# Masks of a top-k attention kernel, turned by transposing DMA in place of TensorE and ScalarE

## The chip, the cores and the metric

One NeuronCore of a Trainium2 chip runs the kernel. Its engines are TensorE (PE; PEld is its weight load), VectorE (DVE), ScalarE (ACT), GpSimd (POOL) and SyncE (SP), which only issues transfers. The metric is the device time of one execution in microseconds (us), as a median of several runs.

## What is computed

A layer norm, then an attention with selected keys and a small feed-forward network, both added to the input. There are 4 batches of 2048 tokens, 256 wide, with 16 heads of 16. Each query attends to the last 128 tokens of its batch (the window) and to 64 of the other 1920, which it selects by an index score. Cut to what matters:

```python
q_idx = x @ wqi.T + bqi
k_idx = x[:, :A] @ wki.T + bki                       # A = 2048 - 128 = 1920
idx_scores = relu(einsum('bse,bae->bsa', q_idx, k_idx))
_, top_idx = top_k(idx_scores, 64)
k_g, v_g = gather(k_assoc, top_idx), gather(v_assoc, top_idx)
scores = concatenate([q . k_g, q . k_work]) * scale  # k_work: the last 128
out = softmax(scores) @ [v_g, v_work] @ wo.T + bo
```

## The kernel before

Nothing is gathered. All 2048 keys are scored for every query, and the 1920 - 64 keys that a query left out get -1e30 added before the exponential. Work is done in 16 chunks of 512 queries, each of 4 tiles of 128 queries.

**Phase one** (16 blocks, k = 0 to 15) normalises, projects q, k, v and the index vectors, and stores them to DRAM. Beside blocks 4 to 15 it already makes the selection for the first tiles ("beside" jobs, in slots numbered eight to a block).

**Phase two** takes the 16 chunks n. A chunk has 64 steps: 4 quads of 4 heads by 16 key tiles of 128 keys. In a step TensorE makes the scores (L1244), adds the masks (L1153, `exclude`; left out in the last key tile, which is the window), and one step later weighs the values (L1192); ScalarE takes the exponentials (L997). Steps 16t to 16t + 15 are also the slot in which VectorE selects for one tile to come (`topk_op`): eight pairs of MAX8 (L260) and MATCH_REPLACE8 (L262), one operation a step, which leave -1 at the 64 selected scores, and at the end of the sixteenth step `left_out` (L266), a 128 queries x 1920 keys bf16 tile with 1 where a key was left out. TensorE needs it with the keys on the partitions, in `masks` (15 key tiles x 512 queries; two buffers, one for the chunk at work and one for the next). So `left_out` is turned, 15 blocks of 128x128 a tile.

Around this there are small jobs that share one PSUM bank, `misc`, one after the other: TensorE fills it, and VectorE or ScalarE empties it (`misc_filled`, `misc_drained`). Their steps are a table written out by `misc_jobs`: norm at steps 0, 1, 3, 4 (L1167), turn at 7, 9 (L1173), proj at 12, 14 (L1181) finish the chunk before; sixteen window jobs (L1124, emptied by VectorE, L1015) from step 15 on and the shift job at step 51 (L1159) bound the scores of the next chunk. In the kernel before, two mask jobs a tile stand in this table, at steps 6 and 13 of each sixteen: TensorE turns 8 and then 7 blocks (L233), and ScalarE copies them to `masks` (L249). The index scores of a tile to come are a pair of products at steps 5 and 11 of each sixteen (L1142), which do not use `misc`.

In chunk n the masks are turned for tiles 4n + 4 to 4n + 7, while VectorE selects for tiles 4n + 5 to 4n + 8. SyncE's program for a chunk, in its order: load the residual to `y` (L897); once the chunk before is wholly done, load the queries of the next chunk in six transfers, each waiting for the last (L211); the index queries of four tiles (L198), behind waits on TensorE; after the first of them the result of the chunk before is stored (L915); at last, behind the shift job, twelve small transfers that bring the shift rows to the queries (L880), for which TensorE waits at the start of the next chunk. All transfers of SyncE are issued in program order, and a wait of one holds all behind it.

Of the kernel before, what the change touches and what calls it, by code (L numbers as in the profile page):

```python
# [10 lines left out]
P = 128  # L11
# [65 lines left out]
def misc_jobs():  # L77

    at = {}
    for i in range(TILES):  # L80
        at[i + (i > 1)] = ("norm", i)
    at[7], at[9] = ("turn", 0), ("turn", 1)
    at[12], at[14] = ("proj", 0), ("proj", 1)
    for t in range(TILES):
        for i, r in enumerate((6, 13)):
            at[WINDOW_STEPS * t + r] = ("mask", (t, i))
    free = [s for s in range(WINDOW_STEPS - 1, 3 * WINDOW_STEPS) if s not in at and s % WINDOW_STEPS not in PAIR_STEPS]
    for i in range(TILES * QUADS):
        at[free[i]] = ("window", (i // QUADS, i % QUADS))
    at[3 * WINDOW_STEPS + 3] = ("shift", 0)  # L90
    return at
# [2 lines left out]
INDEX_LEAD, TOPK_LEAD, MASK_LEAD = 6, 5, 4  # L94
INDEX_PIECES = 4
PIECE = ASSOC // INDEX_PIECES
MASK_SPLIT = (0, 8, ASSOC_TILES)
PRO_JOBS = INDEX_LEAD * INDEX_PIECES + MASK_LEAD * 2 + TILES * QUADS + 1


def needed(n, kind, arg):

    if kind in ("norm", "turn", "proj"):
        return n > 0
    if kind == "mask":
        return TILES * n + arg[0] + MASK_LEAD < TOKENS // P
    return n + 1 < CHUNKS


# [34 lines left out]

SELECT_JOBS = INDEX_LEAD * INDEX_PIECES + MASK_LEAD * 2


def pro_job(kind, g, i=0):  # L150

    if kind == "index":
        return 4 * g + i if g < 2 else 8 + 6 * (g - 2) + 2 + i
    if kind == "mask":
        return 8 + 6 * g + i
    return SELECT_JOBS + (4 * g + i if kind == "window" else TILES * QUADS)


# [8 lines left out]
class Selection:  # L167


    def __init__(self, nc, ctx, index_qk, ident_b):  # L170
        f32, bf16 = mybir.dt.float32, mybir.dt.bfloat16

        def sb(name, shape, dt=f32):
            return ctx.enter_context(nc.sbuf_tensor(name, shape, dt))

        def sem(name):
            return ctx.enter_context(nc.semaphore(name))

# [12 lines left out]
        self.index_q_loaded = [sem(f"index_q_loaded{p}") for p in range(2)]  # L191
        self.index_k_loaded = sem("index_k_loaded")
        self.misc_filled, self.misc_drained = sem("misc_filled"), sem("misc_drained")
        self.topk_step, self.topk_done = sem("topk_step"), sem("topk_done")

    def load_index_q(self, sp, tile, p):
        for half in range(2):
# [26 lines left out]
        self.nc.tensor.matmul(self.misc[:, 0:PIECE], self.index_q[p][rows, :], self.index_k[rows, at:at + PIECE],  # L224
                         start=True, stop=True).then_inc(self.misc_filled, 1)

    def fill_mask(self, pe, count, tile, i):

        pe.wait_ge(self.misc_drained, count)
        pe.wait_ge(self.topk_done, tile + 1)  # L230
        lo, hi = MASK_SPLIT[i], MASK_SPLIT[i + 1]
        for a in range(lo, hi):
            tr = self.nc.tensor.transpose(self.misc[:, :].bitcast(mybir.dt.bfloat16)[:, (a - lo) * P:(a - lo + 1) * P],  # L233
                                     self.left_out[:, a * P:(a + 1) * P], self.ident_b[:, :])
        tr.then_inc(self.misc_filled, 1)

    def drain_index(self, act, count, tile, p, i):

        act.wait_ge(self.misc_filled, count + 1)
# [2 lines left out]
        self.nc.scalar.activation(self.index_scores[p][:, i * PIECE:(i + 1) * PIECE], self.misc[:, 0:PIECE], mybir.ActivationFunctionType.Relu)\  # L242
            .then_inc(self.misc_drained, 1)

    def drain_mask(self, act, count, masks_u, t, i):

        act.wait_ge(self.misc_filled, count + 1)
        lo, hi = MASK_SPLIT[i], MASK_SPLIT[i + 1]
        self.nc.scalar.copy(masks_u[:, lo:hi, t * P:(t + 1) * P],  # L249
                       self.misc[:, :].bitcast(mybir.dt.bfloat16)[:, 0:(hi - lo) * P].rearrange("p (a s) -> p a s", s=P)).then_inc(self.misc_drained, 1)  # L250

    def topk_op(self, dve, tile, p, r, scored_by=None):

        if r < 2 * (TOPK // 8):
            if r == 0:
                dve.wait_ge(*scored_by)
            else:
                dve.wait_ge(self.topk_step, 2 * (TOPK // 8) * tile + r)
            if r % 2 == 0:
                self.nc.vector.max(self.top8[:, :], self.index_scores[p][:, :]).then_inc(self.topk_step, 1)  # L260
            else:
                self.nc.vector.match_replace(self.index_scores[p][:, :], self.top8[:, :], self.index_scores[p][:, :], -1.0)\  # L262
                    .then_inc(self.topk_step, 1)
        else:
            dve.wait_ge(self.topk_step, 2 * (TOPK // 8) * (tile + 1))
            self.nc.vector.tensor_scalar(self.left_out[:, :], self.index_scores[p][:, :], 0.0, None, mybir.AluOpType.is_ge)\  # L266
                .then_inc(self.topk_done, 1)

# [29 lines left out]
def phase_one(nc, select, x_rows, wq, bq, wk, bk, wv, bv, wo, bo, wqi, bqi, wki, bki, Win, bin_, W1, b1, W2, b2,  # L298
# [19 lines left out]
    with ExitStack() as ctx:  # L318
# [69 lines left out]

        BESIDE_JOBS = {4 * g + i: ("index", g, i) for g in range(2) for i in range(INDEX_PIECES)}
        for g in range(MASK_LEAD):  # L390
            for i in range(2):
                BESIDE_JOBS[4 + OPS * (g + 1) + 4 + i] = ("mask", g, i)
            for i in range(INDEX_PIECES):
                BESIDE_JOBS[4 + OPS * (g + 1) + 6 + i] = ("index", g + 2, i)

# [19 lines left out]
        def _(sp):  # L415
# [12 lines left out]
            def block_of(k, m, u):  # L428
# [7 lines left out]
                for g in range(2, INDEX_LEAD + 1):  # L436
                    if k == {2: 5, 3: 5, 4: 8, 5: 10, 6: 13}[g]:
                        sp.wait_ge(select.misc_filled, pro_job("index", g - 2, 3) + 1)
                        select.load_index_q(sp, g, g % 2)

                sp.wait_ge(res_ready, k + 1)
                sp.wait_ge(xn_ready, k + 1)
                after = (k + 2) % CHUNKS
# [60 lines left out]
        def _(act):  # L504
# [22 lines left out]
            def beside(k, point):  # L527

                if slot(k, point) in BESIDE_JOBS:
                    kind, g, i = BESIDE_JOBS[slot(k, point)]  # L530
                    if kind == "index":
                        select.drain_index(act, pro_job(kind, g, i), g, g % 2, i)
                    else:
                        select.drain_mask(act, pro_job(kind, g, i), select.first_masks, g, i)

            def block_of(k, m, u):
                for c in range(CC):
# [45 lines left out]
        def _(dve):  # L583
# [62 lines left out]
            def beside(k, point):  # L646

                if 0 <= slot(k, point) - 4 < TOPK_LEAD * OPS:
                    g, r = divmod(slot(k, point) - 4, OPS)
                    if r == OPS - 1 and g > 0:  # L650
                        dve.wait_ge(select.misc_filled, pro_job("mask", g - 1, 1) + 1)
                    select.topk_op(dve, g, g % 2, r, (select.misc_drained, pro_job("index", g, 3) + 1))

            def block_of(k, m, u):
# [51 lines left out]
        def _(pe):  # L706
# [24 lines left out]
            def beside(k, point):  # L731

                if slot(k, point) in BESIDE_JOBS:
                    kind, g, i = BESIDE_JOBS[slot(k, point)]
                    if kind == "index":
                        select.fill_index(pe, pro_job(kind, g, i), g, g % 2, i, 1)
                    else:
                        select.fill_mask(pe, pro_job(kind, g, i), g, i)

            def block_of(k, m, u):  # L740
                pe.wait_ge(xn_ready, k + 1)
# [70 lines left out]
def phase_two(nc, select, q_parts, k_parts, values, index_qk, residual, out_rows,  # L812
# [8 lines left out]
    with ExitStack() as ctx:  # L821
# [54 lines left out]
        def _(sp):  # L876
# [9 lines left out]
            for m in range(CHUNKS // 2):  # L886
                for u in range(2):
# [13 lines left out]
                        select.load_queries(sp, q_parts, queries[1 - u], q_loaded[1 - u], n + 1)  # L901
                    for t in range(TILES):

                        tile = TILES * n + t + INDEX_LEAD + 1
                        if tile < TOKENS // P:
                            if t > 0:
# [56 lines left out]
        def _(act):  # L963
# [23 lines left out]
            for m in range(CHUNKS // 2):  # L987
                for u in range(2):
                    n = 2 * m + u
                    for s in range(STEPS):  # L990
# [8 lines left out]
                                                 .rearrange("p (a s) -> p a s", a=2), ACT.Exp).then_inc(exps_done, 1)  # L999
                        if s % KEY_TILES == 0 and s > 0:  # L1000
                            save_outs(n, s // KEY_TILES - 1)
                        if s in JOBS[n]:
                            pos, kind, arg = JOBS[n][s]
                            if kind == "mask":
                                select.drain_mask(act, jobs_before(n) + pos, masks[1 - u], *arg)
                        if pair_at(n, s):
                            drain_pair(n, *pair_at(n, s))
                    save_outs(n, QUADS - 1)
# [2 lines left out]
        def _(dve):  # L1011
# [51 lines left out]
            for m in range(CHUNKS // 2):  # L1063
                for u in range(2):
# [13 lines left out]
                    for s in range(STEPS):  # L1078
# [26 lines left out]
                        select.topk_op(dve, tile, p, r, scored_by)  # L1105
                        if r == WINDOW_STEPS - 1:

                            dve.wait_ge(misc_filled, jobs_before(n) + job_position(n, "mask", (t, 1)) + 1)
                            select.topk_op(dve, tile, p, r + 1)
            last = jobs_before(CHUNKS)  # L1110
            for q in range(QUADS):
# [7 lines left out]
        def _(pe):  # L1119
# [85 lines left out]
            for m in range(CHUNKS // 2):  # L1205
                for u in range(2):
                    n = 2 * m + u

                    pe.wait_ge(misc_drained, jobs_before(n))
                    pe.wait_ge(shift_loaded[u], 16 * SHIFT_LOADS * (m + 1))  # L1210
                    with pe.If(use_all != 0):
                        for q in range(QUADS):
                            pe.wait_ge(keys_loaded[q], 16 * QUAD_LOADS * (n // (CHUNKS // BATCH) + 1))
# [18 lines left out]
                    for s in range(STEPS):  # L1232
# [18 lines left out]
                        if s in JOBS[n]:  # L1251
                            pos, kind, arg = JOBS[n][s]
                            count = jobs_before(n) + pos
                            if kind == "mask":
                                select.fill_mask(pe, count, TILES * n + arg[0] + MASK_LEAD, arg[1])
                            elif kind == "window":
                                if arg == (0, 0):
                                    pe.wait_ge(q_loaded[1 - u], 16 * len(PAIRS) * (m + u + 1))
                                    pe.wait_ge(window_loaded, 16 * len(PAIRS) * ((n + 1) // (CHUNKS // BATCH) + 1))
# [50 lines left out]
```

## Time and profile before

| | |
|---|---|
| median of 3 runs (lowest, highest) | 3259.45 us (3257.5, 3260.03) |
| profiled execution, its span | 3267.49 us, 3265.3 us |
| granted TensorE clock, mean | 0.977 of full speed |
| busy share: PE, DVE, ACT, POOL | 94%, 83%, 75%, 11% |
| chain that ended last: PE, DVE, ACT, DMA | 64%, 10%, 8%, 0% |

A busy share is the part of the span in which an engine has an instruction in work. TensorE's instructions are pipelined, so its share is no measure of its peak. The chain of work that ended last is followed back from the last instruction, at each step to what released it. In rows of the timeline the columns are start, duration, engine, line, operation and tiles, with the idle time before it and its releaser in brackets.

### The profile page before, as it was taken

How to read it: one execution, taken by the hardware profiler on the slowest of the kernel's cores; microseconds unless marked ns; L12 is line 12 of the kernel's file. 1: busy time of each engine (PE TensorE's matmuls, PEld its weight loads, DVE VectorE, ACT ScalarE, POOL GpSimd, SP SyncE). 2: the span in 40 equal slices, each digit the busy share in tenths (PEclk: the TensorE clock that was granted, in tenths of full speed). 3: DMA queues.
4: the chain of work that ended last, by engine and by line, in shares of the span. 5: the costliest groups of instructions: out<-in, count | busy, mean ns of one | idle time of the engine just before them, and what ended most of it. 6: DMA issues, size and time to landing. Idle time of an engine off the chain costs nothing.

```text
span 3265.3 us, 97048 instructions
## 1 busy us (share of the span) xinstructions
PE 3061.3 (94%) x44346; PEld 1172.9 (36%) x44346; DVE 2701.0 (83%) x2541; ACT 2446.6 (75%) x2735; POOL 346.3 (11%) x491
## 2 busy tenths in 40 slices
PE   6788885999999999999999999999999999999998
PEld 3344441333333333333333333333333333333333
DVE  3399875899999999989898989899999999999400
ACT  3455552887878787878787878788887878787886
POOL 2333345000000011000000111000001110000000
PEclk8899996999999999999999999999999999999999
DMA  3643349010110223110101131101011321000000
GB/s 115 133 126 122 121 128 125 4 30 10 26 25 20 44 45 63 23 30 11 30 22 41 41 64 32 37 4 29 22 30 40 64 48 30 14 20 19 9 15 8
DMA packets 158334, 148.58 MB, mean 46 GB/s; under 512 B 53331, under 2 KB 147542, under 8 KB 157910
## 3 DMA queue, kind: packets, MB, share of 16 engines
q1 hardware_dynamic: 139766, 104.24, 12.7%
q0 software_dynamic: 16256, 37.64, 6.6%
q8 instruction: 359, 5.88, 0.8%
q14 instruction: 65, 0.53, 0.1%
q10 hardware_dynamic: 1888, 0.28, 0.1%
HBM read 86.26 MB, written 55.05 MB: 43 GB/s over the span
## 4 chain that ended last, share of the span: by engine, by line
PE 64%; DVE 10%; ACT 8%; issue 3%; DMA 0%; SPq 0%; DVEq 0%
PE outs L1192 23%; PE scores L1244 21%; PE scores L1153 9%; ACT probs L997 5%; PE scores L1142 4%; DVE top L260 3%; DVE index_scores L262 3%; DVE maxima L1015 2%; ACT masks L249 2%; PE misc L1181 2%; PE misc L1124 2%; PE misc L1167 1%; DVE left_out L266 1%; PE misc L233 1%; PE misc L1173 1%
## 5 line engine op out<-in xcount | busy, mean ns | idle before, releaser
L997 ACT ACTIVATE probs<-scores 128x1024 f32<-128x1024 f32 x2048 | 1981.6, 1022 | 529.7 <-PE scores L1153 502.5
L260 DVE MAX8 top<-index_scores 128x8 f32<-128x1920 f32 x512 | 1103.9, 2156 | 10.1 <-issue 0.9
L1244 PE MATMUL scores<-queries,keys 99*32 99x512 bf16 x16384 | 1081.7, 380 | 32.3 <-DMA queries<-shift_parts 20.7
L1192 PE MATMUL outs<-probs,v_sb 128*17 128x512 f32 x8192 | 1081.4, 600 | 25.6 <-ACT probs L997 18.7
L262 DVE MATCH_REPLACE8 index_scores<-top,index_scores 128x1920 f32<-128x1920 f32 x512 | 1096.8, 2142 | 0.0
L1244 PEld LDWEIGHTS scores<-queries,keys 99*32 99x32 bf16 x16384 | 470.2, 96 | 884.2 <-issue 591.2
L1153 PE MATMUL scores<-masks,exclude_diag 32*32 32x512 bf16 x15360 | 418.8, 386 | 0.0
L1153 PEld LDWEIGHTS scores<-masks,exclude_diag 32*32 32x32 bf16 x15360 | 132.3, 88 | 409.9 <-issue 409.9
L1192 PEld LDWEIGHTS outs<-probs,v_sb 128*17 128x17 f32 x8192 | 136.7, 95 | 289.0 <-issue 149.2
L1015 DVE TENSOR_REDUCE maxima<-misc 128x4 f32<-128x512 f32 x256 | 174.2, 680 | 59.9 <-PE misc L1124 59.6
L1034 DVE RECIPROCAL inverse<-misc 128x16 f32<-128x16 f32 x64 | 15.9, 249 | 194.4 <-PE misc L1167 194.4
L942 POOL DMA_DIRECT2D v_sb<-values x208 | 111.5, 538 | 353.1 <-DMA v_sb<-values 290.7
L1124 PE MATMUL misc<-window_keys,queries 96*128 96x128 bf16 x1024 | 104.9, 227 | 39.5 <-DVE maxima L1015 26.4
L1142 PE MATMUL scores<-index_k,index_q 64*128 64x480 f32 x464 | 125.7, 619 | 0.0
L249 ACT COPY masks<-misc 128x1024 bf16<-128x1024 bf16 (+1 forms) x128 | 123.7, 966 | 0.6 <-PE misc L233 0.6
L759 PE MATMUL bank<-xnT,wT 128*128 128x512 f32 x256 | 120.6, 619 | 0.0
L937 POOL DMA_DIRECT2D keys<-k_parts x96 | 50.5, 528 | 630.9 <-PE outs L1192 355.5
L979 ACT ACTIVATE index_scores<-scores 128x960 f32<-128x960 f32 x116 | 113.4, 978 | 0.0
L203 POOL DMA_DIRECT2D index_k<-index_qk x8 | 4.3, 541 | 1009.9 <-PE scores L1142 1002.1
L1124 PEld LDWEIGHTS misc<-window_keys,queries 96*128 96x128 bf16 x1024 | 59.6, 99 | 112.3 <-DVE maxima L1015 60.7
L561 ACT ACTIVATE hidden<-sT,b_c,w_c 128x512 f32<-128x512 f32 x128 | 97.5, 820 | 0.0
L662 DVE SCALAR_TENSOR_TENSOR rest<-bank,bq_c,parts 128x512 f32<-128x512 f32 x32 | 23.9, 746 | 84.5 <-ACT squares L555 84.4
(107 smaller groups left out, 1606.3 us busy)
## 6 DMA issues: line engine op xcount, KB each, us to landing
queries<-q_parts SPq DMA_DIRECT2D x96, 256.0 KB, 4.1
keys<-k_parts POOLq DMA_DIRECT2D x96, 256.0 KB, 4.8
q_parts<-parts SPq DMA_DIRECT2D x32, 384.0 KB, 2.7
k_parts<-parts SPq DMA_DIRECT2D x32, 384.0 KB, 2.7
x_in<-in_L_attn_x_dram SPq DMA_DIRECT2D x18, 512.0 KB, 3.8
values<-v_out SPq DMA_DIRECT2D x16, 544.0 KB, 5.3
residual<-res SPq DMA_DIRECT2D x16, 512.0 KB, 2.9
y<-residual SPq DMA_DIRECT2D x16, 512.0 KB, 3.9
```

Source lines behind the costliest of these rows:

```text
L249: self.nc.scalar.copy(masks_u[:, lo:hi, t * P:(t + 1) * P], self.misc[:, :].bitcast(mybir.dt.bfloat16)[:, 0:(hi - lo) * P].rearrange("p (a ...
L260: self.nc.vector.max(self.top8[:, :], self.index_scores[p][:, :]).then_inc(self.topk_step, 1)
L262: self.nc.vector.match_replace(self.index_scores[p][:, :], self.top8[:, :], self.index_scores[p][:, :], -1.0)\
L759: mm = nc.tensor.matmul(out_bank(f"{name}{o}")[:, :], wT[:, i, c, o * P:(o + 1) * P], xnT[:, c], start=c == 0, stop=c == CC - 1)
L979: nc.scalar.activation(select.index_scores[p][:, :].rearrange("p (a c) -> p a c", a=2)[:, :, i * PIECE:(i + 1) * PIECE], scores[:, buf * 2 ...
L997: nc.scalar.activation(probs[s % 2][:, 2 * h:2 * h + 2], scores[:, buf * 2 * CHUNK:(buf + 1) * 2 * CHUNK] .rearrange("p (a s) -> p a s", a ...
L1015: nc.vector.reduce_max(maxima[:, t, 4 * q:4 * q + 4], misc[:, :].rearrange("p (h w) -> p h w", h=4), AX.X)\
L1124: mm = nc.tensor.matmul(misc[:, j * WINDOW:(j + 1) * WINDOW], queries[u][0:STACK, 4 * q + j, t * P:(t + 1) * P], window_keys[0:STACK, 4 * ...
L1142: mm = nc.tensor.matmul(score_bank(turn, half)[:, 0:PIECE], select.index_q[p][rows, :], select.index_k[rows, i * PIECE:(i + 1) * PIECE], s ...
L1153: mm = nc.tensor.matmul(score_bank(turns_before(n, s) + j // 2, j % 2)[to, :], exclude_diag[at, at], masks[u][at, tile, :], start=False, s ...
L1192: mm = nc.tensor.matmul(outs[32 * j:32 * j + V_COLS, :], v_sb[:, q, j, kt * V_COLS:(kt + 1) * V_COLS], probs[s % 2][:, j], start=kt == 0, ...
L1244: mm = nc.tensor.matmul(score_bank(turn, j)[c * BLOCK:(c + 1) * BLOCK, :], keys[0:ROWS, head, at:at + BLOCK], queries[u][0:ROWS, head, :], ...
```

## The change

TensorE's transposes of `left_out` and ScalarE's copies of them are gone. In their place SyncE issues, for each tile, fifteen DMA transfers of 128x128 bf16 from `left_out` to `masks` that transpose on the way (`turn_mask`). VectorE, before it writes the next `left_out`, waits for all fifteen transfers of the tile before (semaphore `masks_turned`), and TensorE waits for the sixty of a chunk before it starts it. The mask jobs leave the table of `misc`, and the window jobs, which take the free steps, move up. The two kernels' line numbers differ.

```diff
 def misc_jobs():
-    for t in range(TILES):
-        for i, r in enumerate((6, 13)):
-            at[WINDOW_STEPS * t + r] = ("mask", (t, i))
...
-    def drain_mask(self, act, count, masks_u, t, i):
...
+    def turn_mask(self, sp, tile, masks_u):
+
+        sp.wait_ge(self.topk_done, tile + 1)
+        at = tile % TILES * P
+        for a in range(ASSOC_TILES):
+            sp.dma_start(masks_u[:, a, at:at + P], self.left_out[:, a * P:(a + 1) * P], transpose=True)\
+                .then_inc(self.masks_turned, 16)
...
             dve.wait_ge(self.topk_step, 2 * (TOPK // 8) * (tile + 1))
+            if tile > 0:
+                dve.wait_ge(self.masks_turned, 16 * ASSOC_TILES * tile)
             self.nc.vector.tensor_scalar(self.left_out[:, :], ...
...  phase one, SyncE, block k
+                if k in (7, 9, 11, 13):
+                    select.turn_mask(sp, (k - 7) // 2, select.first_masks)
                 sp.wait_ge(res_ready, k + 1)
...  phase two, SyncE, chunk n
                     for t in range(TILES):
+                        tile = TILES * n + t + MASK_LEAD
+                        if tile < TOKENS // P:
+                            if t == 0:
+                                sp.wait_ge(scored, turns_before(n, 0))
+                            select.turn_mask(sp, tile, masks[1 - u])
                         tile = TILES * n + t + INDEX_LEAD + 1
...  phase two, ScalarE, step s
-                            if kind == "mask":
-                                select.drain_mask(act, jobs_before(n) + pos, masks[1 - u], *arg)
...  phase two, VectorE
-                            dve.wait_ge(misc_filled, jobs_before(n) + job_position(n, "mask", (t, 1)) + 1)
...  phase two, TensorE, start of a chunk
+                    pe.wait_ge(select.masks_turned, 16 * ASSOC_TILES * TILES * (n + 1))
...  phase two, TensorE, step s
-                            if kind == "mask":
-                                select.fill_mask(pe, count, TILES * n + arg[0] + MASK_LEAD, arg[1])
```

SyncE's transfers in one chunk of phase two, before (`queries<-q_parts` are the six loads, `queries<-shift_parts` the shift rows):

```order
L897 DMA y<-residual 128x4x256
L211 DMA queries<-q_parts 16x16x512 x6
L198 DMA index_q<-index_qk 64x128 x2
L915 DMA out_dram<-y 128x4x256
L198 DMA index_q<-index_qk 64x128 x6
L880 DMA queries<-shift_parts 1x16x128 x12
```

And now:

```order
L875 DMA y<-residual 128x4x256
L204 DMA queries<-q_parts 16x16x512 x6
L233 DMA_TRANSPOSE masks<-left_out 128x128 x15
L191 DMA index_q<-index_qk 64x128 x2
L898 DMA out_dram<-y 128x4x256
L233 DMA_TRANSPOSE masks<-left_out 128x128 x15
L191 DMA index_q<-index_qk 64x128 x2
L233 DMA_TRANSPOSE masks<-left_out 128x128 x15
L191 DMA index_q<-index_qk 64x128 x2
L233 DMA_TRANSPOSE masks<-left_out 128x128 x15
L191 DMA index_q<-index_qk 64x128 x2
L858 DMA queries<-shift_parts 1x16x128 x12
```

Sixty transposing transfers stand in the chunk, fifteen of them between the loads of the queries and the first index queries, fifteen ahead of the last index queries and the shift rows.

TensorE at the thirteenth and fourteenth step of a sixteen in phase two, before (`scores<-queries,keys` opens a step):

```order
L1244 MATMUL scores<-queries,keys 32x512 x16
L1153 MATMUL scores<-masks,exclude_diag 32x512 x16
L1192 MATMUL outs<-probs,v_sb 17x512 x4
L1244 MATMUL scores<-queries,keys 32x512 x16
L1153 MATMUL scores<-masks,exclude_diag 32x512 x16
L233 MATMUL misc<-ident_b,left_out 128x128 x7
L1192 MATMUL outs<-probs,v_sb 17x512 x4
```

And now:

```order
L1223 MATMUL scores<-queries,keys 32x512 x16
L1131 MATMUL scores<-masks,exclude_diag 32x512 x16
L1170 MATMUL outs<-probs,v_sb 17x512 x4
L1223 MATMUL scores<-queries,keys 32x512 x16
L1131 MATMUL scores<-masks,exclude_diag 32x512 x16
L1170 MATMUL outs<-probs,v_sb 17x512 x4
```

Seven transposes are gone from between the masks' products and the values.

## Rows read from the trace of the kernel before

**Rows 1.** The page: span, and each engine's busy time, share and instructions.
```profile
span 3265.3 us, 97048 instructions
PE 3061.3 (94%) x44346; PEld 1172.9 (36%) x44346; DVE 2701.0 (83%) x2541; ACT 2446.6 (75%) x2735; POOL 346.3 (11%) x491
```

**Rows 2.** One chunk: length, busy PE, PEld, DVE, ACT, POOL, clock, DMA share, GB/s.
```profile
1389.85:1559.98 170.13, 166.70 (x2702) 61.11 (x2698) 158.51 (x132) 139.10 (x148) 0.00 (x0) 1.00 0.09 20
```

**Rows 3.** TensorE's timeline: masks' jobs at steps 22 and 29, window jobs behind them.
```profile
1453.05 0.43 PE L1153 MATMUL scores<-masks,exclude_diag 32*32 32x512 bf16 x16
1453.42 0.62 PE L233 MATMUL misc<-ident_b,left_out 128*128 128x128 bf16 x8
1453.97 1.05 PE L1192 MATMUL outs<-probs,v_sb 128*17 128x512 f32 x8
...
1455.82 0.43 PE L1153 MATMUL scores<-masks,exclude_diag 32*32 32x512 bf16 x16
1456.43 0.40 PE L1124 MATMUL misc<-window_keys,queries 96*128 96x128 bf16 x4 [0.18 <-ACT masks L249]
...
1472.37 0.56 PE L233 MATMUL misc<-ident_b,left_out 128*128 128x128 bf16 x7
1472.86 1.05 PE L1192 MATMUL outs<-probs,v_sb 128*17 128x512 f32 x8
...
1483.11 0.40 PE L1124 MATMUL misc<-window_keys,queries 96*128 96x128 bf16 x4 [0.50 <-DVE maxima L1015]
```

**Rows 4.** Groups by line: busy us, mean ns, idle before and its releaser.
```profile
L249 ACT COPY masks<-misc 128x1024 bf16<-128x1024 bf16 (+1 forms) x128 | 123.7, 966 | 0.6 <-PE misc L233 0.6
```

**Rows 5.** VectorE's timeline in the same chunk: its waits, and `left_out`.
```profile
1391.65 0.26 DVE L1034 RECIPROCAL inverse<-misc 128x16 f32<-128x16 f32 x1 [2.81 <-PE misc L1167]
...
1410.59 0.69 DVE L1044 COPY heads_out<-misc 128x512 f32<-128x512 f32 x1 [1.34 <-PE misc L1173]
...
1425.17 0.69 DVE L1051 TENSOR_TENSOR y<-misc,y 128x512 f32<-128x512 f32 x1 [2.30 <-PE misc L1181]
...
1432.22 0.69 DVE L1051 TENSOR_TENSOR y<-misc,y 128x512 f32<-128x512 f32 x1 [2.03 <-PE misc L1181]
...
1437.80 1.16 DVE L266 TENSOR_SCALAR left_out<-index_scores 128x1920 bf16<-128x1920 f32 x1
...
1475.71 0.69 DVE L1015 TENSOR_REDUCE maxima<-misc 128x4 f32<-128x512 f32 x1 [0.43 <-PE misc L1124]
...
1519.57 1.16 DVE L266 TENSOR_SCALAR left_out<-index_scores 128x1920 bf16<-128x1920 f32 x1
...
1527.69 0.28 DVE L1020 TENSOR_SCALAR shift_parts<-misc 64x128 bf16<-64x128 f32 x1 [0.44 <-PE misc L1159]
```

**Rows 6.** SyncE's timeline in the same chunk and at the next one's start.
```profile
1389.85 21.66 SPq L211 DMA_DIRECT2D queries<-q_parts  x6
1411.55 1.50 SPq L198 DMA_DIRECT2D index_q<-index_qk  x2
...
1528.89 8.41 SPq L880 DMA_DIRECT2D queries<-shift_parts  x12
...
1559.98 0.33 SPq L211 DMA_DIRECT2D queries<-q_parts  x1
```

**Rows 7.** DMA: SyncE's queue, and issues with KB and median us to landing.
```profile
q1 hardware_dynamic: 139766, 104.24, 12.7%
...
index_q<-index_qk SPq DMA_DIRECT2D x128, 32.0 KB, 2.6
queries<-shift_parts SPq DMA_DIRECT2D x192, 4.0 KB, 1.7
```

**Rows 8.** SyncE's timeline in phase one: `x_in` at blocks 6, 7 and 8.
```profile
212.91 0.37 SPq L444 DMA_DIRECT2D x_in<-in_L_attn_x_dram  x1
...
239.59 0.37 SPq L444 DMA_DIRECT2D x_in<-in_L_attn_x_dram  x1
...
267.98 0.38 SPq L444 DMA_DIRECT2D x_in<-in_L_attn_x_dram  x1
```

More of the change, by code:

```diff
@@ L96 @@
 PIECE = ASSOC // INDEX_PIECES
-MASK_SPLIT = (0, 8, ASSOC_TILES)
-PRO_JOBS = INDEX_LEAD * INDEX_PIECES + MASK_LEAD * 2 + TILES * QUADS + 1
+PRO_JOBS = INDEX_LEAD * INDEX_PIECES + TILES * QUADS + 1
 def needed(n, kind, arg):
@@ L104, in needed @@
         return n > 0
-    if kind == "mask":
-        return TILES * n + arg[0] + MASK_LEAD < TOKENS // P
     return n + 1 < CHUNKS
@@ L142, in stand @@
     engine.sem_inc(passed, 1)
-SELECT_JOBS = INDEX_LEAD * INDEX_PIECES + MASK_LEAD * 2
+SELECT_JOBS = INDEX_LEAD * INDEX_PIECES
 def pro_job(kind, g, i=0):
     if kind == "index":
-        return 4 * g + i if g < 2 else 8 + 6 * (g - 2) + 2 + i
-    if kind == "mask":
-        return 8 + 6 * g + i
+        return INDEX_PIECES * g + i
     return SELECT_JOBS + (4 * g + i if kind == "window" else TILES * QUADS)
@@ L194, in __init__ @@
         self.topk_step, self.topk_done = sem("topk_step"), sem("topk_done")
+        self.masks_turned = sem("masks_turned")
     def load_index_q(self, sp, tile, p):
@@ L225, in fill_index @@
                          start=True, stop=True).then_inc(self.misc_filled, 1)
[L227 to L235, printed above, removed]
     def drain_index(self, act, count, tile, p, i):
@@ L243, in drain_index @@
             .then_inc(self.misc_drained, 1)
-    def drain_mask(self, act, count, masks_u, t, i):
[L247 to L250, printed above, removed]
+    def turn_mask(self, sp, tile, masks_u):
[4 more added lines that the diff above has]
+                .then_inc(self.masks_turned, 16)
     def topk_op(self, dve, tile, p, r, scored_by=None):
@@ L390, in phase_one @@
         for g in range(MASK_LEAD):
-            for i in range(2):
-                BESIDE_JOBS[4 + OPS * (g + 1) + 4 + i] = ("mask", g, i)
             for i in range(INDEX_PIECES):
@@ L530, in beside @@
                     kind, g, i = BESIDE_JOBS[slot(k, point)]
[L531 to L534, printed above, removed]
+                    select.drain_index(act, pro_job(kind, g, i), g, g % 2, i)
             def block_of(k, m, u):
@@ L649, in beside @@
                     g, r = divmod(slot(k, point) - 4, OPS)
-                    if r == OPS - 1 and g > 0:
-                        dve.wait_ge(select.misc_filled, pro_job("mask", g - 1, 1) + 1)
                     select.topk_op(dve, g, g % 2, r, (select.misc_drained, pro_job("index", g, 3) + 1))
@@ L734, in beside @@
                     kind, g, i = BESIDE_JOBS[slot(k, point)]
[L735 to L738, printed above, removed]
+                    select.fill_index(pe, pro_job(kind, g, i), g, g % 2, i, 1)
             def block_of(k, m, u):
@@ L1001, in _ @@
                             save_outs(n, s // KEY_TILES - 1)
-                        if s in JOBS[n]:
-                            pos, kind, arg = JOBS[n][s]
-                            if kind == "mask":
-                                select.drain_mask(act, jobs_before(n) + pos, masks[1 - u], *arg)
                         if pair_at(n, s):
@@ L1253, in _ @@
                             count = jobs_before(n) + pos
-                            if kind == "mask":
-                                select.fill_mask(pe, count, TILES * n + arg[0] + MASK_LEAD, arg[1])
-                            elif kind == "window":
+                            if kind == "window":
                                 if arg == (0, 0):
```

## The prediction

> **What bounds the kernel now.** First the page: TensorE is busy for 94% of the span and VectorE for 83% [rows 1]. A whole-span share hides the stages, so next the windows of one chunk of phase two, cut where SyncE starts to load the next queries (the start of a chunk, since that waits for the chunk before): 170.13 us from 1389.85 to 1559.98, TensorE busy for 166.70 at full clock, VectorE for 158.51, ScalarE for 139.10, the DMA engines for 0.09 of their time [rows 2, 6]. So TensorE sets the pace, VectorE is close behind it, ScalarE has 31 us to spare and the DMA engines nearly everything. Then VectorE's timeline for where it waits: 2.81 us at step 0, 1.34 at step 9's turn, 2.30 and 2.03 at steps 12 and 14, 0.43 at a window, 0.44 at the shift job, every one for a TensorE job in `misc` [rows 5]. That is 9.35 of its 11.6 idle us. The other way TensorE waits for VectorE only where windows follow each other: 0.50 us at step 33, behind a `left_out` [rows 3]. The selection of a tile is thus a second chain a few us behind the first, and what the change gives TensorE it can keep only while VectorE has those waits to give.
>
> **What it removes.** A mask job of eight blocks holds TensorE from 1453.42 to 1453.97, 0.55 us, one of seven from 1472.37 to 1472.86, 0.49 [rows 3]. Eight a chunk: 4 x 1.04 = 4.16. The next job in `misc` must wait for ScalarE's copy: the window job at 1456.43 begins 0.61 us after its masks' product, where the mask job at 1453.42 began 0.37 after its own, so 0.24 more [rows 3]. Such a job follows at four of the eight places (steps 7, 14, 23, 30); 4 x 0.21 = 0.85, with 0.24 as the upper case. Together 5.0 us a chunk. The copies on ScalarE, 128 at 966 ns [rows 4], are 7.7 us a chunk of an engine with 31 idle; I give them nothing beyond that.
>
> Can VectorE follow? Between its wait at step 14 and the one at the next step 0 it has 0.43 + 0.44 + 2.81 = 3.68 us of waits [rows 5], and TensorE loses six mask jobs there, 6 x 0.52 + 2 x 0.21 = 3.55. It just fits, and over the whole chunk 9.35 against 5.0. The window jobs move up into steps 22 and 29 and end two steps earlier: they cost VectorE the same, and TensorE no longer meets the 0.50 us wait at step 33, a possible extra of up to 1 us. I take 5.0 a chunk, from 4.0 (VectorE takes one back) to 6.0. Masks are turned in chunks 0 to 14: 15 x 5.0 = 75.
>
> In phase one four tiles are turned. The block with the first two mask jobs took 267.98 - 239.59 = 28.39 us, the one before it 26.68 [rows 8], and four index jobs are in the difference too; I take 1 us a tile, 4 in all.
>
> **What it adds.** Sixty transfers a chunk on SyncE and two waits. The trace shows no transposing transfer, so its pace x (us from one to the next, fifteen in a row with no wait between) is bounded by the nearest rows. The same 32 KB, as `index_q`, issue two in 1.50 us, 0.75 each; the twelve 4 KB ones take 8.41, 0.70 each [rows 6, 7]. That is the lower end. If each had to land before the next went, x would be the 2.6 us from issue to landing of the 32 KB ones [rows 7]. Far above lies a transfer cut into its 2-byte elements: SyncE's queue took 0.127 x 16 x 3265.3 us for 139,766 packets, 47.5 ns each, so 16,384 packets on 16 engines are 48.6 us [rows 1, 7]. Nothing in the code waits between two of the fifteen, and in bytes and partitions they are most like the `index_q` transfers, so I take x near that row, 0.75, and allow it to be twice that.
>
> What x must stay under, by the places where the new waits stand:
>
> First tile of a chunk. SyncE reaches `turn_mask` only after six loads of queries, at 1411.55, 21.7 us into the chunk, though `left_out` was ready before it. Behind it stands VectorE's next `left_out`, at 1437.80 [rows 5, 6], 1.5 earlier with step 6's and 13's gain: 24.8 us. 15x + 1.7 for the last landing (that of the small transfers [rows 7]) fits while x is below 1.54. What is held when it doesn't: VectorE's queue, so the window job it should empty at step 16, so TensorE.
>
> Second and third tile. From one `left_out` to the next, at least 37 us; fits below 2.3.
>
> Fourth tile. `left_out` is written at 1519.57 + 1.16 = 1520.73, the next chunk starts at 1559.98, some 1.2 earlier with this stretch's gain: 38.1 us [rows 5, 6]. In it must go 15x, the index queries (1.50), the shift rows now queued behind them (8.41) and their landing (1.7): 15x + 11.6, which fits below 1.77. What is held here is TensorE's first product of the chunk. That is the step by which moving the work to SyncE also moves its old transfers: their cover was that SyncE had nothing to do.
>
> At x = 0.75 the needs are 13 us of 24.8 and 23 of 38.1: the added work is hidden and costs 0. At twice that, 24.2 and 34.1, still hidden. In phase one fifteen transfers at 1.5 stand ahead of `x_in` and the stores, 22.5 us, in blocks of 27 to 28 us whose loads are used a block later: 0.
>
> The Trainium skill, "Vector Engine: DVE Perf Modes", § The three transpose paths and its rules, puts a 128x128 bf16 transpose at 390 ns on TensorE and 1309 ns in DMA, and says to use TensorE where PSUM will do. The row here has 0.55 us for eight in TensorE's pipeline, far under the page's price for one; its DMA figure as x would be 19.6 + 1.7 = 21.3 us of 24.8, so the sum stays the same with a thinner margin.
>
> **The sum.** 75 + 4 = 79 us off the profiled execution's 3267.49 us (span 3265.3, 2.2 around it). The median is 0.99754 of that execution, so 3188.5 becomes 3181. With 4.0 and 6.0 a chunk, 3200 and 3165.
>
> **Rivals.** (A) *The transfers run one after the other, and SyncE's queue becomes the bound: slower.* At x = 2.6 a tile's fifteen are 39 us. First tile: 39 + 1.7 - 24.8 = 15.9 late. Third: about 3. Fourth: 39 + 11.6 - 38.1 = 12.5. Together 31.4, less 5.0: +26 a chunk, +396 in fifteen; in phase one 39 us against blocks of 28.4 may cost 11 each, 42 more: near 3690. The point where it decides: the lateness 15x - 23.1 and 15x - 26.5 together reach 5.0 at x = 1.82. For it: even the 4 KB transfers take 1.7 us to land [rows 7], so most of a small transfer's time is not its bytes, and transposing may add to it. Against it: issues 0.70 apart with landings of 1.7 us show that transfers on this queue do overlap [rows 6, 7]. Chance 0.29, of which 0.03 is the case of elements, which would multiply the time. "DMA: Bandwidth & Descriptors" in the Trainium skill (§ Rules for kernel authors) says that under 64 KB one pays mostly overhead, which speaks for this rival.
>
> (B) *VectorE becomes the bound.* It has 3.68 us of waits after step 14, some tenths of which are no true slack, since TensorE's next norm job waits for the one before. If everything TensorE gains after step 14 stays with VectorE but half, the chunk gains 1.5 + 1.8 = 3.3, 50 in all: 3205 to 3210; if x is near 1.6 as well, up to 3250. Faster still. Chance 0.13.
>
> (C) *No change*: x between about 1.75 and 1.9, where lateness eats the gain: 3255 to 3265. Chance 0.06.
>
> (D) *The change does not do what it says*, TensorE's step being set by ScalarE. The products follow the mask job at once when it ends [rows 3], and ScalarE is idle for 31 us of the chunk [rows 2]; what chance it has I leave inside (B).
>
> **How the numbers follow.** The forecast (x below 1.55, 4 to 6 us a chunk) has 0.52; with (B) faster is 0.65, same (within 0.2%, about 6.5 us, which is what a measurement of this kernel can tell from nothing) 0.06, slower 0.29. The likeliest case by itself has 3160 to 3205. To hold 8 in 10 the range must go into (A): up to x = 2.27, where the lateness is 18.4 and the chunk 13.4 us longer, 3259 + 201 = 3460; above it I leave 0.17, below 3160 0.03.
>
> **What would show it.** In the profile after: DMA_TRANSPOSE issues spaced by x; no idle time of VectorE before a `left_out` that ends with a DMA of `masks`; the first product of a chunk not waiting for `queries<-shift_parts` or `masks`; chunk starts 165 us apart; VectorE's wait at step 0 down from 2.81 to near nothing, its waits at steps 12 and 14 still there. Wrong if spacing is above 1.8, seen first as a wait of VectorE at the first `left_out` of a chunk.

## Result: 0.4% faster, where 2.4% was forecast

| | before | changed |
|---|---|---|
| median of 15 runs, us | 3258.59 | 3247.83 |
| lowest, highest | 3254.07, 3264.67 | 3233.06, 3266.71 |
| profiled execution, span | 3267.49, 3265.3 | 3266.71, 3264.5 |

The ratio is 0.9963, with a 95% interval of 0.9946 to 0.9979: 10.8 us gained of the 78 forecast, inside the stated range and on the stated side, but far from the stated size. The runs of the changed kernel are spread over 34 us, those of the one before over 11. The profiled execution of the changed kernel is the longest of its fifteen, so its trace shows the loss somewhat larger than the median does.

The page of the changed kernel: the rows that answer to [rows 1], TensorE's granted clock in 40 slices, and SyncE's queue [rows 7]:

```profile
span 3264.5 us, 95847 instructions
PE 3001.5 (92%) x43386; PEld 1121.0 (34%) x43386; DVE 2697.2 (83%) x2541; ACT 2342.0 (72%) x2607; POOL 349.3 (11%) x491
PEclk8899987999999999899999998999999998999999
q1 hardware_dynamic: 293366, 135.82, 18.4%
```

TensorE and ScalarE have lost 60 and 105 us of work and the span has not moved. TensorE now idles instead. Two chunks side by side show where; the columns are those of [rows 2]. First an ordinary chunk and then chunk 4 of the changed kernel:

```profile
1393.69:1558.13 164.44, 162.16 (x2642) 57.74 (x2638) 156.82 (x131) 132.61 (x140) 0.00 (x0) 1.00 0.15 32
1195.21:1393.69 198.48, 165.58 (x2641) 58.02 (x2637) 159.70 (x134) 132.70 (x140) 22.97 (x43) 0.92 0.28 49
```

And chunk 4 of the kernel before, in which GpSimd also worked:

```profile
1218.69:1389.85 171.16, 166.88 (x2702) 61.02 (x2697) 158.50 (x132) 139.11 (x148) 20.04 (x39) 1.00 0.25 44
```

The ordinary chunk is 164.44 us long against 170.13 [rows 2]: 5.7 gained. Chunk 4 is 198.48 against 171.16: 27.3 lost. The starts of the chunks, read off the first query load of each, give the whole account (profiled executions, changed minus before, us):

| stretch | difference |
|---|---|
| up to the first query load of phase two | -7.8 |
| chunk 0 | +2.7 |
| chunks 1 to 3, 5 to 7, 9 to 11, 13 | -58.4 |
| chunks 4, 8, 12 | +27.3, +20.5, +23.4 |
| from the start of chunk 14 | -8.6 |

Chunks 4, 8 and 12 are the first of a new batch. In each TensorE stands once for a long time. Its waits, longest kinds first (us in total, times, longest), in the changed kernel:

```profile
PE scores L1223 <- issue: 68.3, 6, 26.0
PE misc L1102 <- DVE maxima L994: 38.7, 30, 10.2
```

and the first of these kinds in the kernel before, of which 7.1 us stand at the start of phase two and 3.0 at the place that follows (0.85 and 2.19):

```profile
PE scores L1244 <- issue: 11.5, 6, 4.0
```

The place in chunk 4, on TensorE's timeline:

```profile
1352.07 1.90 PE L1223 MATMUL scores<-queries,keys 99*32 99x512 bf16 x16 [25.97 <-issue]
1353.90 0.65 PE L1131 MATMUL scores<-masks,exclude_diag 32*32 32x512 bf16 x16
1354.48 1.85 PE L1170 MATMUL outs<-probs,v_sb 128*17 128x512 f32 x8
1356.16 1.04 PE L1223 MATMUL scores<-queries,keys 99*32 99x512 bf16 x16
```

The profile names no releaser ("issue"), but the program does: this is step 48, where TensorE waits for `keys_loaded[3]`, the keys and values of the last quad. GpSimd loads them, 76 transfers for a batch, 19 for each of the four quads, and within a quad each is issued only when the one before has landed. They begin when the batch before has used its first quad (chunk 3, after step 15). The first and last of them in the kernel before:

```profile
1096.92 0.86 POOL L937 DMA_DIRECT2D keys<-k_parts  x1 [118.51 <-PE outs L1192]
1346.53 0.56 POOL L942 DMA_DIRECT2D v_sb<-values  x1 [2.46 <-DMA v_sb<-values]
```

in whose TensorE the matching place is

```profile
1348.56 1.05 PE L1244 MATMUL scores<-queries,keys 99*32 99x512 bf16 x16 [0.85 <-issue]
```

and in the changed kernel:

```profile
1077.64 0.78 POOL L920 DMA_DIRECT2D keys<-k_parts  x1 [118.98 <-PE outs L1170]
...
1350.03 0.56 POOL L925 DMA_DIRECT2D v_sb<-values  x1 [1.73 <-DMA v_sb<-values]
```

TensorE's product follows the last issue by 2.0 us wherever it waits for it. From its first issue to its last the chain took 249.6, 252.1 and 247.4 us before, and 272.4, 268.3 and 267.2 now. Before, it ended just as TensorE came to need it: a second bound, hidden by a tie. Of the 34.0 us by which chunk 4 is longer than the ordinary chunk, 26.0 are this wait and 1.5 the like one at step 32; 3.4 are TensorE's busy time, 165.58 instead of 162.16 at the lower clock.

### The profile page after: what moved, and what is told of

Read it like the earlier page. It is cut to its first block, busy times and chain, and to the rows that moved or that the text cites. A ratio compares the mean times of both kernels' runs of the same rounds, so it can differ in the third digit from the quotient of the medians.

```text
span 3264.5 us, 95847 instructions
## 1 busy us (share of the span) xinstructions
PE 3001.5 (92%) x43386; PEld 1121.0 (34%) x43386; DVE 2697.2 (83%) x2541; ACT 2342.0 (72%) x2607; POOL 349.3 (11%) x491
## 3 DMA queue, kind: packets, MB, share of 16 engines
q1 hardware_dynamic: 293366, 135.82, 18.4%
## 4 chain that ended last, share of the span: by engine, by line
PE 69%; DVE 5%; issue 4%; SPq 3%; DMA 2%; ACT 2%; DVEq 0%
PE outs L1170 27%; PE scores L1223 24%; PE scores L1131 10%; PE scores L1120 3%; SPq L233 3%; PE misc L1102 2%; ACT probs L980 2%; DVE top L244 2%; PE misc L1159 2%; DVE index_scores L246 1%; DMA queries<-q_parts 1%; DVE maxima L994 1%; PE misc L1145 1%; DVE left_out L252 1%; DMA masks<-left_out 1%
## 5 line engine op out<-in xcount | busy, mean ns | idle before, releaser
L1223 PE MATMUL scores<-queries,keys 99*32 99x512 bf16 x16384 | 1086.9, 381 | 89.4 <-issue 68.3
L252 DVE TENSOR_SCALAR left_out<-index_scores 128x1920 bf16<-128x1920 f32 x64 | 74.2, 1160 | 23.0 <-DMA masks<-left_out 21.1
```

Source lines behind the costliest of these rows:

```text
L1223: mm = nc.tensor.matmul(score_bank(turn, j)[c * BLOCK:(c + 1) * BLOCK, :], keys[0:ROWS, head, at:at + BLOCK], queries[u][0:ROWS, head, :], ...
```

## What of the forecast is seen in the profile

The transfers, with KB where the page has it and the median us to landing, as in [rows 7]:

```profile
keys<-k_parts POOLq DMA_DIRECT2D x96, 256.0 KB, 5.6
masks<-left_out SPq DMA_TRANSPOSE x960, 2.4
```

and before, `keys` landed in

```profile
keys<-k_parts POOLq DMA_DIRECT2D x96, 256.0 KB, 4.8
```

SyncE in the ordinary chunk, to be read beside [rows 6]:

```profile
1393.69 21.29 SPq L204 DMA_DIRECT2D queries<-q_parts  x6
1415.09 21.54 SPq L233 DMA_TRANSPOSE masks<-left_out  x15
...
1521.86 21.36 SPq L233 DMA_TRANSPOSE masks<-left_out  x15
1543.26 1.24 SPq L191 DMA_DIRECT2D index_q<-index_qk  x2
1544.55 8.35 SPq L858 DMA_DIRECT2D queries<-shift_parts  x12
```

Fifteen take 21.5 us, so x is 1.43. VectorE's waits in this chunk and at the next step 0, beside the first four of [rows 5]:

```profile
1395.49 0.26 DVE L1013 RECIPROCAL inverse<-misc 128x16 f32<-128x16 f32 x1 [1.82 <-PE misc L1145]
...
1413.63 0.69 DVE L1023 COPY heads_out<-misc 128x512 f32<-128x512 f32 x1 [0.54 <-PE misc L1151]
...
1428.22 0.69 DVE L1030 TENSOR_TENSOR y<-misc,y 128x512 f32<-128x512 f32 x1 [2.30 <-PE misc L1159]
...
1434.57 0.69 DVE L1030 TENSOR_TENSOR y<-misc,y 128x512 f32<-128x512 f32 x1 [1.33 <-PE misc L1159]
...
1559.92 0.26 DVE L1013 RECIPROCAL inverse<-misc 128x16 f32<-128x16 f32 x1 [0.47 <-PE misc L1145]
```

VectorE has given its slack: 0.47 us is left at the next step 0, where 2.81 was [rows 5], and none at the windows. And where the transfers met other traffic, VectorE did wait for them, once in chunk 0 and once in each of chunks 4, 8 and 12. The first `left_out` of chunk 0:

```profile
581.88 1.16 DVE L252 TENSOR_SCALAR left_out<-index_scores 128x1920 bf16<-128x1920 f32 x1 [10.25 <-DMA masks<-left_out]
```

## Experiments

Each median is over all runs of its experiment. Ratios are to the kernel before, run beside it on the same chip. Waits and chains are those of the one profiled execution.

**Without the turning.** The two waits, of VectorE and of TensorE, are shortened to match.

```diff
 def turn_mask(self, sp, tile, masks_u):
+        if tile >= 2 * TILES:
+            return
         sp.wait_ge(self.topk_done, tile + 1)
...
```

> The changed kernel with the masks turned for the first eight tiles only; later chunks use those masks again, so the turning, its transfers and its two waits are left out from chunk 1 on. Theory A (transfers for the masks slow GpSimd's serial chain of key and value loads, for which TensorE waits at step 48 of chunks 4, 8 and 12): the chain goes back from 267 to 272 us to about 249, TensorE's waits there fall from 26.0, 20.9 and 18.5 us to about 9 each (the part that comes from TensorE being early), and the time is about 3200 us. Rival B (the three waits are only TensorE arriving early at loads that take what they always took): they stay near 20 us, and the time is about 3235. Chunks without a batch change stay at 164.4 us in both.

Measured: 3186.83 us (3183.3 to 3196.76, 4 runs), ratio 0.9792 [0.9772, 0.9812]. The waits at step 48 are 2.8, 7.5 and 4.2 us:

```profile
PE scores L1225 <- issue: 14.5, 3, 7.5
```

The chain takes 242.8, 247.4 and 244.2 us, and its `keys` loads land in 4.8 us again. Chunks without a batch change still take 164.4. So B has at most 14.5 of the 65.4 us that these waits are in the changed kernel's trace (25.97 + 20.94 + 18.52); the other 51 come from the transfers. The run also gives a lower bound for what the removed work was worth: 72 us in the median, with 14.5 of waits still in it, where 78 were forecast.

**The kernel before, plus transfers.** The turning beside it is of a constant, to a scratch tile.

```diff
+    def turn_mask(self, sp, tile):
+        sp.wait_ge(self.topk_done, tile + 1)
+        ...
+        for a in range(ASSOC_TILES):
+            if a > 0 and a % 2 == 0:
+                sp.wait_ge(self.masks_turned, 16 * (ASSOC_TILES * tile + a))
+            sp.dma_start(self.beside_masks[:, a % 2, :], self.ident_b[:, :], transpose=True)\
+                .then_inc(self.masks_turned, 16)
...
```

> The kernel before, with all its mask jobs on TensorE and ScalarE, and beside them fifteen transposing transfers a tile on SyncE of a constant 128x128 tile into a scratch tile that nobody reads (issued in pairs, since the scratch tile has two places). Theory A: ordinary chunks stay at 170.1 us, the chain of key and value loads grows from 250 to near 268 us, and TensorE, not early here, waits some 18 us at step 48 of chunks 4, 8 and 12: about 3313 us. Rival B: no such wait, about 3259.

Measured: 3358.62 us (3352.3 to 3368.58, 4 runs), ratio 1.0319 [1.0297, 1.0342]: 100 us slower, twice the forecast, and in the main not by my mechanism. Two in flight at a time, fifteen take SyncE 28 us and not 21.5, and SyncE's own transfers behind them gave way first:

```profile
1032.59 27.83 SPq L262 DMA_TRANSPOSE beside_masks<-ident_b  x15
1060.46 1.23 SPq L200 DMA_DIRECT2D index_q<-index_qk  x2
1061.74 8.08 SPq L895 DMA_DIRECT2D queries<-shift_parts  x12
```

```profile
PE scores L1262 <- DMA queries<-shift_parts: 53.9, 12, 20.6
PE scores L1262 <- issue: 20.0, 8, 5.8
```

Of the 53.9 us, 20.6 stand at the start of phase two, as in every kernel here; the other 33 are the start of a chunk waiting for the shift rows, the prediction's fourth-tile condition (x below 1.77) met from the wrong side at 27.83 / 15 = 1.86. Twenty-eight us of work ahead of a queue's old transfers is thus too much here. These waits are a third of the 100 us. In the profiled execution phase two's first query load is 10.5 us later than before and chunk 0 is 5.3 longer, and after the stops TensorE works longer at a lower clock (chunk 4: busy for 171.24 us instead of 166.88, granted clock 0.98 instead of 1.00); what is left is not taken apart. As a measure of the load chain the run is confounded: TensorE was itself late, and the chains of 260.6, 251.2 and 261.6 us made it wait at step 48 only 1.2 and 5.8 us.

**All of GpSimd's loads let go, in both kernels.**

```diff
-                    if b > 0 and n > 0:
-                        pool.wait_ge(keys_loaded[q], landed + 16 * n)
                     pool.dma_start(dst, src).then_inc(keys_loaded[q], 16)
...
-                    if b > 0:
-                        pool.wait_ge(keys_loaded[q], landed + 16 * (len(PAIRS) + i))
```

> The changed kernel with GpSimd's key and value loads issued without waiting for one another (their order and number are the same). Theory A: the chain of 267 to 272 us shrinks to well under 240, TensorE's three waits at step 48 are gone, and the time is 3248 - 65 = about 3183 us; chunks 4, 8 and 12 take the 164.4 us of the others but for what the now denser loads cost VectorE at the first left_out of a chunk (4 us each so far). If the loads are held by something else than their own waits (rival: GpSimd's issue or the queue), the waits stay and so does 3248.

> The kernel before with the same edit of GpSimd's loads. Theory A: TensorE waited there only 1 to 5 us, three times, so the time falls by 5 to 11 us, to about 3250; the difference to the changed kernel with the same edit is then the 5.7 us a chunk that the mask jobs cost, some 70 to 80 us.

Measured: the changed kernel 3262.43 us (3258.41 to 3266.32, 10 runs), ratio 1.0013 [1.0003, 1.0022]; the kernel before 3319.02 us (3314.11 to 3322.77, 4 runs), ratio 1.0187 [1.017, 1.0204]. Both expectations missed, by 79 and 69 us. The long wait at step 48 is gone, the `keys` loads now land in 11.2 us, and instead chunks 3, 7 and 11 of the changed kernel take 183 to 186 us and 4, 8 and 12 take 175 to 177. On TensorE, in the middle of one group of products with no wait in the program:

```profile
2554.22 1.03 PE L1166 MATMUL outs<-probs,v_sb 128*17 128x512 f32 x2
2560.80 1.05 PE L1166 MATMUL outs<-probs,v_sb 128*17 128x512 f32 x3 [5.54 <-issue]
```

The window around it shows the granted clock at 0.90 and the DMA engines busy for 0.70 of their time:

```profile
2500.00:2570.00 70.00, 57.80 (x906) 18.24 (x906) 62.04 (x46) 46.29 (x50) 15.31 (x30) 0.90 0.70 80
```

The kernel before, as it was, has only two such stops, of 3.1 and 4.0 us at the start of phase two, where the first batch's loads go without waits. With the edit it has nine more, of 2.1 to 4.5 us. Its six chunks with loads are then 58 us longer together, 35 of it TensorE's idle time and 23 its busy time, at granted clocks of 0.96 to 0.99. The cause of the stops stays open: the page lists a queue "instruction" on the same engines (q8), and late instructions might look like this, but no run tests it. What is shown is that these dense loads cost more than they free in both kernels.

**Only the value loads let go, in both kernels.** Of the 76 transfers these are the 52 small ones; only the second pair of removed lines above goes.

> The changed kernel with only GpSimd's 52 value loads of a batch change issued without waiting for one another; the 24 larger key loads still go one by one. If the three waits of TensorE at step 48 come from the length of the serial chain, and the loss of the run with all waits gone came from the density of the key loads, then the chain shrinks from 270 to about 190 us, the waits are gone, no idle times of 2 to 6 us appear in the middle of TensorE's groups, and the time is about 3190 us. If any denser loading costs TensorE as much as it frees, it stays near 3250.

> The kernel before with the same edit of the value loads, as the control: TensorE waited there 1 to 5 us three times, so about 3250 us. The distance to the changed kernel with this edit is then some 60 us or more, against 11 us between the two kernels as they are.

Measured: the changed kernel 3188.15 us (3182.69 to 3203.98, 6 runs), ratio 0.9785 [0.9763, 0.9806]: the time is as expected. From the first key load to the end of the last value loads' issue the chains are 155.7, 158.3 and 154.9 us, shorter than the 190 expected. TensorE has no wait left at step 48 and, after the start of phase two, no stop of over 2 us inside a group; what remains is 3.7, 3.0 and 2.0 us without a named releaser at the first products of chunks 4, 8 and 12. These chunks take 172.3, 175.6 and 172.1, and VectorE's waits for masks stay:

```profile
DVE left_out L252 <- DMA masks<-left_out: 18.8, 3, 10.7
```

The kernel before: 3257.28 us (3252.51 to 3261.14, 10 runs), ratio 0.9992 [0.9978, 1.0006], nothing, where I had expected 8 us: its three chunks took 171.2, 174.7 and 170.1 and take 170.1, 171.2 and 170.1. The tie was nearly free for it. So the two kernels differ by 69 us with this edit and by 11 without it, which is the missing gain.

**The first tile's transfers between the query loads.** In chunk 0 they stay where they were.

```diff
             sp.dma_start(rows, src).then_inc(loaded, 16)
+            beside(n)
...
+    def beside(i):
+        if i < 5:
+            select.turn_mask(sp, first, masks[1 - u], range(3 * i, 3 * i + 3))
...
```

> The changed kernel with the first tile's fifteen transfers issued between the six loads of the queries, three behind each, from chunk 1 on. VectorE's waits for masks at the start of chunks 4, 8 and 12 (together 12 us) go away. If the chain of key loads sets the end of those stretches, as I now think, the 12 us come back as longer waits at step 48 and the time stays near 3248; if VectorE's wait counted by itself, it falls to about 3236.

> Both edits of the changed kernel: value loads without waits, and the first tile's transfers between the query loads. With the chain of loads out of the way VectorE's waits at chunks 4, 8 and 12 count, so some 10 us below the run with free value loads alone: about 3180 us. The rival says no difference between the two.

Measured: alone 3249.63 us (3236.83 to 3268.89, 10 runs), ratio 0.9971 [0.9949, 0.9992], against the changed kernel's 0.9963: no change, as expected of a wait that stands in front of a later bound. VectorE's three waits are gone (one is left, of 10.2, in chunk 0), and TensorE's rose from 68.3 us in 6 waits to

```profile
PE scores L1232 <- issue: 78.9, 7, 25.7
```

With free value loads: 3187.71 us (3179.53 to 3190.34, 5 runs), ratio 0.9781 [0.976, 0.9803]. Expected was 3180; the difference to 3188.15 is none that these runs can tell, so the expectation missed in the median. The trace has chunks 4, 8 and 12 at 168.2, 166.8 and 171.7, but it is of the fastest of five executions, and the one with free value loads alone is of the slowest of six, so the two do not settle it; it also has one stop of 4.1 us inside a group, in chunk 12. With free value loads, both versions beat the kernel before by 2.2% and the changed kernel by 1.8%.

**No turning in the chunks of the load chain.**

```diff
+def turns(tile):
+    n = tile // TILES - 1
+    return n < 3 or n % 4 in (1, 2)
...
-        for a in range(ASSOC_TILES):
+        for a in range(ASSOC_TILES if turns(tile) else 0):
...
```

> The changed kernel with no turning in the two chunks in which each chain of key and value loads runs (3 and 4, 7 and 8, 11 and 12; their masks are older ones), and with all of it in the other chunks. If the transfers cost time only by slowing that chain, the chains go back to about 245 us, TensorE's waits at step 48 to the 3 to 7 us of the run without turning, and the time to its 3187 within 5, although 36 of its 56 tiles after the first eight are still turned. If the transfers cost something everywhere, it lies between 3187 and 3248 by their share, near 3225.

Measured: 3199.03 us (3197.63 to 3205.7, 4 runs), ratio 0.9815 [0.9794, 0.9835]. (The tiles still turned after the first eight are 32, not the 36 that I wrote.) Taking away 24 of 56 tiles there gives 49 of the 61 us between the changed kernel and the one without turning; their share by number would have been 26. The time is 12 us above the run without turning, where at most 5 were expected. The chains take 252.1, 249.9 and 244.7 us and the waits

```profile
PE scores L1234 <- issue: 27.6, 3, 12.2
```

are 13 us more than without turning, as much as the time. Why the first two chains are 7 and 5 us longer than the third, with no mask transfer beside them, stays open; the chains of the kernel before, without such transfers either, differ by 5 among themselves.

**Eight of fifteen.**

```diff
-        for a in range(ASSOC_TILES):
+        for a in range(ASSOC_TILES if tile < 2 * TILES else 8):
...
```

> The changed kernel with eight of the fifteen transfers of a tile from the ninth tile on (the other seven blocks keep older masks). The chain is 243 to 247 us with no transfers and 267 to 272 with fifteen. If the lengthening goes by their number it is about 257 here, TensorE's three waits at step 48 are some 14 us each, and the time is about 3218, half way. If it is a matter of one queue holding another whenever both are in use, it stays near 3248.

Measured: 3233.2 us (3220.72 to 3236.86, 4 runs), ratio 0.9918 [0.9899, 0.9937]. The chains of its profiled execution take 252.3, 256.8 and 261.6 us, 256.9 in the mean where 257 was expected, and the three waits 51.0 us in total. The mean fits a lengthening by the number of transfers; the time, by the medians, is a quarter of the way and not half. The profiled execution, at 3220.72 the fastest of the four, is about half way. Number alone does not set it, though: the kernel before with all fifteen transfers, in pairs and over 28 us, had chains only 8 us longer in the mean than without them.

## Why the prediction was wrong

**What bounds the kernel: half right.** TensorE first and VectorE close behind it holds for ten chunks. I read "the DMA engines nearly everything [to spare]" from one window in which GpSimd did nothing, and took it for phase two; the same window one chunk earlier has a DMA share of 0.25 and GpSimd at work. The page had the hint that I passed over: GpSimd idle for 290.7 us ahead of its value loads, waiting for its own landings. TensorE's waits with no releaser named, 3.0 us at step 48, were a fainter one.

**What it removes: right, a little low.** 5.0 a chunk was forecast, 5.7 measured in the ordinary chunks, inside 4.0 to 6.0. Of the 5.7, 4.5 are TensorE's busy time (166.70 to 162.16) and 1.2 its idle time, from which the 0.50 at step 33 [rows 3] is gone, as the text allowed. VectorE did follow: its wait at step 0 shrank to 0.47, those at steps 12 and 14 stayed at 2.30 and 1.33. Phase one, with the start of phase two, gave 7.8 and not 4. (One sum is off: with 4.0 a chunk it gives 3196 and not 3200.)

**The pace x: mis-sized, without harm by itself.** I took 0.75 with twice that allowed; it is 1.43. The conditions of the first tile (x below 1.54) and of the fourth (1.77) were both met in ordinary chunks, with about 2 us to spare at the first. Where GpSimd's loads ran they were not: the first fifteen of chunk 4 took 25.43 us (x 1.70), those of chunk 12 25.96 (1.73), and VectorE waited 3.8 and 3.2 us behind them. The Trainium skill, "VectorE: DVE Perf Modes", § The three transpose paths, has 1309 ns for a 128x128 bf16 transpose in DMA. That was nearer than the `index_q` row: the trace has 1234 ns as the median of the instruction on SyncE, and 1.43 us from one to the next.

**The step that failed: "the added work is hidden and costs 0".** It asked only what the sixty transfers hold on SyncE and through the two new waits. It did not ask which other transfers are under way at the same time, and whether they have time to spare. `keys` loads landed in 5.6 us instead of 4.8, in a serial chain of 76 that had no slack against TensorE's 96 steps. A faster TensorE comes early there, which alone costs 14.5 us of waits, and the transfers made the chain 16 to 23 us longer than before and the three waits 51 us longer. Together these are 65.4 us in the trace, where the kernel before had 3.0. In the medians 67 us are missing, and 61 of them come back when no masks are turned from chunk 1 on. That it is the chain and not TensorE or SyncE is shown by the pair with free value loads: 69 us between the two kernels with them, 11 without. VectorE's waits for masks in chunks 4, 8 and 12 cost nothing more, as the run with them removed shows; the one of 10.25 in chunk 0, which no run removes, may be why that chunk lost 2.7 us. How a transposing transfer slows a load of another queue, in the DMA engines or at the memory, no run shows.

**The rivals.** (A) did not come as the bound of the kernel: in ordinary chunks x was 1.43 and nothing was late on SyncE, and its highest value, 1.87 for one tile of chunk 4, held nothing. Its sign, a wait of VectorE at a chunk's first `left_out`, did come in chunks 0, 4, 8 and 12 (21.1 us in all), and in the last three the run without these waits was no faster. (B) did not come: the ordinary chunk gained 5.7 and not 3.3. (D) is refuted by the same 5.7. (C), no change, was given 0.06 for a value of x and nearly came by another way, so that its nearness is no merit of the forecast. The rival that was missing is a bound that is not in the chunk I looked at.

## What to carry to other kernels

Before work is moved to DMA, find every chain of transfers that waits for its own landings, take its length, and compare it with the time its consumer gives it: one that ends on time without a wait in the profile may have no slack at all. Look at the stretches in which such a chain runs and not at the typical one. A wait removed ahead of such a bound comes back behind it, so shorten the chain first, and only as far as its loads do not crowd each other: here the 52 small loads could go freely, and the 24 large ones could not.

## What the runs showed of the hardware

A transposing transfer of 128x128 bf16 within SBUF held SyncE for 1234 ns (median), was issued every 1.43 us in a row of fifteen, landed in 2.4 us (median; 8.3 at most), and counted 160 packets (293,366 - 139,766 over 960). Eight transposes on TensorE held it for 0.55 us [rows 3]. After a stop of 26 us TensorE's sixteen score products took 1.90 us instead of 1.04, for one step; the chunk's granted clock was 0.92. Loading densely cost the engine that computes: with GpSimd's loads let go, `keys` landed in 11.2 us instead of 5.6 in the changed kernel, and the kernel before was 60 us slower, with stops of TensorE of 2.1 to 4.5 us inside groups of products, where the program has no wait.
